# GpSimd's products in quarters, two row turns later in the load queue, and a reordered start on VectorE

### Which function is being tuned?

```python
xn = layernorm(x)                                # x: (16, 2048, 1024) f32
# attention part, SCALE = 1024 ** -0.5
query, key_, value = xn @ Wq, xn @ Wk, xn @ Wv
global_query = sum_s(query * softmax(query * SCALE))        # per sequence, softmax over features
p = global_query * key_
global_key = sum_s(p * softmax(p * SCALE))
attn = query + (global_key * value) @ Wr
# feed-forward part: rows rounded to 8 bits, weights to -1, 0, 1
scale = 1 / mean(abs(w));  wq = clip(round(w * scale), -1, 1) / scale
bitlinear(x, w) = act_quant(x) @ weight_quant(w).T
ffn = bitlinear(silu(bitlinear(xn, w_gate)) * bitlinear(xn, w_up), w_down)
out = x + attn + ffn
```

### What does the change do?

GpSimd multiplies each slice of the key weights in four instructions of 256 columns instead of one of 1024, and signals after the last. In SyncE's program the turn of tile 0 moves behind piece 37 (it was behind piece 29), that of tile 1 behind piece 41 (36), and the second reading of tiles 2 and 3 behind piece 56 (46). On VectorE the first two tiles of the query stage are written out: the maximum of tile 1 and the weighting of tile 0 come ahead of the moments of tile 4, and the weighting of tile 1 ahead of the moments of tile 5.

```diff
@@ sync_prog
             for t in range(2):
                 x_again(t)
-            pieces_through(rounded(rounded_through(17) - 1))
+            pieces_through(rounded(37))
             turn_xi(0)
-            pieces_through(rounded(rounded_through(20) - 1))
+            pieces_through(rounded(rounded_through(22) - 1))
             turn_xi(1)
-            pieces_through(rounded(rounded_through(24) - 1))
+            pieces_through(rounded(rounded_through(28) - 1))
             for t in range(2, 4):
                 x_again(t)
@@ gpsimd_prog
                 if b:
                     e.wait_ge(M["k"], k + 1)
-                e.tensor_tensor(wk_sb[b][:, k * D:(k + 1) * D], slot, gqbc[:],
-                                ALU.mult).then_inc(M["cv_wk"], 1)
+                for i in range(4):
+                    inst = e.tensor_tensor(wk_sb[b][:, k * D + i * 256:k * D + (i + 1) * 256],
+                                           slot[:, i * 256:(i + 1) * 256],
+                                           gqbc[:, i * 256:(i + 1) * 256], ALU.mult)
+                inst.then_inc(M["cv_wk"], 1)
@@ vector_prog
             normalise(2)
             moments(3)
-            for t in range(NT):
+            query_max(0)
+            normalise(3)
+            query_max(1)
+            query_weighted(0)
+            moments(4)
+            normalise(4)
+            query_weighted(1)
+            moments(5)
+            for t in range(2, NT):
                 query_max(t)
                 if t + 3 < NT:
                     normalise(t + 3)
```

### What does the profiler show before the change?

The page is one execution under the profiler, slowest core; times in us unless marked ns, Lnnn a source line. Parts: engine busy times, 40 slices in busy tenths (PEclk is TensorE's granted clock), DMA queues, the critical chain, the costliest instruction groups (busy, mean ns, idle before and its releaser), DMA issues.

```text
span 1765.8 us, 25835 instructions; the slowest of 8 cores (1744.6 to 1765.8 us)
## 1 busy us (share of the span) xinstructions
PE 1682.5 (95%) x7813; PEld 765.2 (43%) x7878; DVE 1147.1 (65%) x1742; ACT 839.2 (48%) x1230; POOL 108.3 (6%) x85
## 2 busy tenths in 40 slices
PE   5888889799899999999999999998999999999999
PEld 2444333244344444444444444443444444444444
DVE  6999798768777777777777766755344343534433
ACT  3888788746556666666656666652011100000000
POOL 0031130000011110111100000000000000000000
PEclk9999999989999999999999999999999999999999
DMA  9999878947534444444324343248887846576571
GB/s 291 322 270 295 244 230 256 273 145 221 178 90 128 128 136 134 128 137 113 103 91 118 108 125 84 84 108 266 215 222 179 199 122 142 125 172 147 137 184 49
DMA packets 303944, 295.83 MB, mean 168 GB/s; under 512 B 208064, under 2 KB 255168, under 8 KB 302912
## 3 DMA queue, kind: packets, MB, share of 16 engines
q1 hardware_dynamic: 292288, 252.22, 52.7%
q10 hardware_dynamic: 11520, 41.95, 6.9%
HBM read 186.12 MB, written 57.67 MB: 138 GB/s over the span
## 4 chain that ended last, share of the span: by engine, by line
PE 79%; DVE 8%; DMA 5%; issue 4%; ACT 2%; SPq 1%; DVEq 0%; ACTq 0%
PE P L1466 22%; PE P L1510 22%; PE P L1448 19%; PE P L1549 6%; PE P L1395 3%; PE P L1401 3%; PE P L1529 3%; DMA wring<-wuT 2%; DVE bnst L594 2%; DVE qneg L612 2%; DMA wring<-wgT 1%; DVE xn L602 1%; DMA xring<-x 1%; DVE w L621 1%; PE P L1292 1%
## 5 line engine op out<-in xcount | busy, mean ns | idle before, releaser
L1197 ACT COPY P<-P 128x512 f32<-128x512 f32 x216 | 123.6, 572 | 643.0 <-PE P L1510 478.6
L1466 PE MATMUL P<-wu,xset 128*128 128x512 fp8e4 x1792 | 425.1, 380 | 0.0
L799 DVE SCALAR_TENSOR_TENSOR h_sb<-P,cgu,g_sb 128x512 f32<-128x512 f32 x256 | 187.0, 749 | 173.6 <-ACT g_sb L1126 148.4
L1510 PE MATMUL P<-wdb,h 128*128 128x512 fp8e4 x1280 | 286.7, 379 | 0.0
L1466 PEld LDWEIGHTS P<-wu,xset 128*128 128x128 f16 x1792 | 175.7, 98 | 212.7 <-issue 2.2
L1448 PE MATMUL P<-gT,xset 128*128 128x512 fp8e4 x896 | 221.9, 380 | 2.9 <-DVE xset L713 2.9
L1510 PEld LDWEIGHTS P<-wdb,h 128*128 128x128 f16 x1280 | 125.2, 98 | 151.0
L1448 PE MATMUL P<-wg,xset 128*128 128x512 fp8e4 x672 | 172.4, 379 | 1.4 <-DMA xset<-xi 1.4
L1140 ACT ACTIVATE hq<-h_sb,hsc 128x1024 int16<-128x1024 f32 x128 | 146.1, 1146 | 21.0 <-DMA hq_s<-hq 15.4
L806 DVE TENSOR_REDUCE hm<-h_sb 128x1 f32<-128x1024 f32 x128 | 150.8, 1214 | 6.3
L1448 PEld LDWEIGHTS P<-gT,xset 128*128 128x128 f16 x896 | 87.9, 98 | 109.1 <-issue 4.4
(11 more groups left out here) (107 smaller groups left out, 1783.4 us busy)
## 6 DMA issues: line engine op xcount, KB each, us to landing
dring<-wdT SPq DMA_DIRECT2D x64, 512.0 KB, 4.0
hq_s<-hq SPq DMA_DIRECT2D x128, 256.0 KB, 2.5
wring<-wuT SPq DMA_DIRECT2D x56, 512.0 KB, 14.3
wring<-wgT SPq DMA_DIRECT2D x50, 512.0 KB, 13.1
xring<-x ACTq DMA_DIRECT2D x32, 512.0 KB, 9.2
xring<-x SPq DMA_DIRECT2D x32, 512.0 KB, 5.4
xres<-x SPq DMA_DIRECT2D x32, 512.0 KB, 5.2
y<-xres ACTq DMA_DIRECT2D x32, 512.0 KB, 5.7
```

The costliest lines, as they stand in the source:

```text
L799: e.scalar_tensor_tensor(h_sb[t % 2][:, jj * 512:(jj + 1) * 512], bank, col(cgu, 2 * t + 1), g, ALU.mult, ALU.mult).then_inc(M["h"], 1)
L1197: e.copy(out, bank).then_inc(M[event], 1)
L1466: inst = e.matmul(side[n % 3], blk(rows_of, k), wu8[:, k * I + jj * 512:k * I + (jj + 1) * 512], start=(k == 0), stop=(k == 7))
L1510: inst = e.matmul(bank, blk(hpart(p, part), k), half(wdb[b], k), start=(k == 0 and not seeded), stop=(k == 15), skip_group_check=True)
```

### What were the times without the change?

| | before |
|---|---|
| median of 3 runs | 1768.36 us (1765.88 to 1902.66) |
| the profiled execution | 1767.63 us |
| its span, slowest core | 1765.8 us (cores 1744.6 to 1765.8) |
| TensorE matmul busy | 1682.5 us, 95% |
| VectorE busy | 1147.1 us, 65% |
| ScalarE busy | 839.2 us, 48% |
| GpSimd busy | 108.3 us, 6% |
| DMA | 295.83 MB, mean 168 GB/s |

### Faster or slower?

Faster: a run takes 0.55% less time than it did.

| | before | with the change |
|---|---|---|
| median of 11 runs each | 1768.36 us (1763.73 to 1902.66) | 1757.83 us (1755.16 to 1882.02) |
| ratio to before | | 0.9945, 95% interval 0.9927 to 0.9963 |
| the profiled execution's span, slowest core | 1765.8 us | 1755.9 us |
| last query weighting starts, mean of 8 cores | 187.3 us | 184.0 us |
| last key weighting starts, mean (slowest core) | 342.5 (346.5) us | 332.7 (334.2) us |

The ratio makes 9.7 us less (6.5 to 12.9): 1768.36 x 0.0055. It comes from the first 335 us. The query stage gives 3.3 us, the key stage 6.5 us more on the mean core, and about 2.6 of these 9.8 us are lost again later; these stage times are from one profiled execution of each kernel.

What follows compares the result with a forecast made beforehand. The change acts in the first 345 us of a 1765.8 us span; behind that TensorE, almost without a gap, bounds the kernel. 1768 - 6 (GpSimd) - 8 (SyncE's order) - 0 (first pass) = 1754 us, range 1741 to 1767.

Steps and rivals of the forecast that it cites:

- VectorE waits for GpSimd's running instruction: VectorE steps beside GpSimd's products: quartered products cut the wait to a quarter; 9 of 12.5 us go, 6 us count.
- the absorption: VectorE's shortened steps: some of the 9 us expected to go is absorbed by waits for ScalarE, so 6 us count.
- The later turns: SyncE's queue: 19 us of waits without weight loads; with both turns later some seven loads go out earlier, 8 us.
- backlog: SyncE's queue before the turns: 13 loads issued in 17 us keep DMA engines busy for more than half of the waits.
- The reordered start: First weight pass on VectorE: same instructions reordered around two tiles, the second exponential waits behind the moments; counted 0.
- What is gained before 345 us reaches the end: After the first 345 us TensorE works almost without a gap, so what is gained by then reaches the end.
- The way to slower: GpSimd's four instructions cost 3.3 us instead of 2.36; ring slots and loads come up to 7 us later: 1775 us.

### Why was the prediction right, and where its size was off?

The forecast was 14 us less, 1754 us with a range of 1741 to 1767; measured were 1757.83 us and 9.7 us less (6.5 to 12.9). The main cause is the quartering of GpSimd's key weight products: alone it makes the kernel 6.7 us faster (ratio 0.9962, 0.9934 to 0.999), and 6.1 us (1758.8 against 1764.9) on the dies whose granted clock was 0.983 or above, called undisturbed here. With the products cut and nothing else, no VectorE step beside them takes more than 0.63 us longer than its kind; beside whole products it was up to 2.17.

**VectorE waits for GpSimd's running instruction: right.** The prediction read, from steps that were never stretched by more than about one product, that VectorE waits until the running GpSimd instruction ends. Beside whole products of 2.36 us the longest excess was 2.17 us, beside quarters of 0.726 us it is 0.61. A ternary step that began 0.08 us after a product's start ended 0.55 us after the product's end. The time that such steps took beyond their own fell from 10.5 to 3.9 us per core on average. The prediction expected 9 us of 12.5 to go on the one core it had read, where 8.7 went, and counted 6 as reaching the end, because some would be absorbed by waits for ScalarE; 6.1 to 6.7 were measured. The size was right, in part by luck: on the average core only 6.6 us went, about what the kernel gained, so no run shows the absorption. Before, the cores had between about 7 and 15 us of it, by where the products happened to fall.

**The later turns: the term that was mis-sized.** The prediction counted 8 us for moving the two row turns behind later loads, because the queue stood for 19 us in front of them and seven loads could go out earlier. With the whole change the loads did go out earlier, the last by 18 us on the slowest core and 14.6 on the mean. But alone the new order was worth 4.2 us on undisturbed dies (standard errors 0.7 and 0.5) and nothing that the slowest of all cores shows (ratio 0.9995, 0.9968 to 1.0022), and on top of the quarters 3.0 us. The step that failed is counting issue times where bytes were short. In the 40 us around the waits, 260 to 300 us, the DMA engines of the slowest core were busy for 0.85 before, so 6 us were idle, not 19, and at 0.97 with the change next to nothing was left (0.77 and 0.94 on the mean core, 9 and 2 us). With the bytes of the up weights' loads behind the turns halved, the kernel with quarters and the old order took 1746.9 us and the whole change, with the new order, 1747.9 us: equal, although the old order's waits of some 9 us in front of each turn were still there. So it is the bytes that set the end of the key stage, and a wait in the queue cost nothing once they were fewer. That it otherwise costs just the transfer time that the backlog in front of it does not cover fits these numbers and was not isolated. The prediction named that backlog, and then valued seven loads without setting them against the idle share.

**The reordered start: right.** It was counted as 0; alone it gives 1765.2 us against 1764.9.

**What is gained before 345 us reaches the end: nearly.** In the profiled executions the key stage ends 9.8 us earlier on the mean core, the span 7.2 us. Where the 2.6 us go was not tried.

**The way to slower did not come.** It had GpSimd's four instructions cost 3.3 us instead of 2.36 and the ring slots come free later. That price was nearly right: 2.90 us by the medians, 3.18 by GpSimd's busy time on the slowest core (50.8 us for 16 products, 39.1 before), because its quarters are stretched beside VectorE as well. But the slots did not come free later. The first load that waits for a slot freed by a ternary step was issued 7.3 us earlier (240.6 to 233.3, mean of the cores), and on the slowest core SyncE waited for GpSimd once from 100 to 345 us, for 1.0 us; its other waits were for VectorE and ScalarE.

### What carries over to other kernels?

Where VectorE steps beside GpSimd work are longer than their kind, subtract the kind's own time: if the excess reaches up to one GpSimd instruction and no further, cut that instruction into shorter ones. Here the longest excess shrank with the instruction's length (2.17 to 0.61 us for 2.36 to 0.726), at the price of a fixed cost for each piece on an engine with time to spare. A wait in a load queue is not idle bandwidth: before moving it, read the DMA share of the stretch, on more than one core, and count no more than what that leaves. When a load order is changed, halving the bytes behind it, once with each order, shows whether the order or the bandwidth sets the end.

### What did the runs show of the hardware?

- A product on 128x256 takes 0.726 us where a quarter of the 128x1024 one would be 0.590, so each further GpSimd instruction costs about 0.14 us. Beside VectorE's work the wait goes both ways: the longest quarter took 1.232 us, the shortest 0.715.
- Only some VectorE operations were stretched: the normalisations and the ternary steps, which read and write SBUF. In the profile after, the row maximum at 220.58 us, which reads SBUF too, took its usual 1.21 us while GpSimd ran quarters one after the other from 215.28 to 221.93 us.
- With the change the DMA engines of the slowest core reached a share of 0.97 at 265 GB/s in the stretch from 260 to 300 us; halving the bytes of the up weights' loads brought 0.72 at 187 GB/s (core 0) and the end of the key stage 7 us forward (332.7 to 325.8, mean of the cores).
